# The first expert stage of a MetaFormer block: the engines' loop over images written out

### Which function is being tuned?

```python
def _L0_ffn_ref(x, gate_w, gate_b, w1, w2, w3):     # x = layer norm of the tokens
    n_experts = w1.shape[0]                         # 16; hidden width 128
    logits = jnp.einsum('bsd,de->bse', x, gate_w) + gate_b
    probs = jax.nn.softmax(logits, axis=-1)
    top_probs, top_idx = jax.lax.top_k(probs, 2)
    top_probs = top_probs / jnp.sum(top_probs, axis=-1, keepdims=True)
    dispatch = jnp.sum(jax.nn.one_hot(top_idx, n_experts, dtype=x.dtype) * top_probs[..., None], axis=-2)
    h1 = jnp.einsum('bsd,edh->bseh', x, w1)
    h2 = jnp.einsum('bsd,edh->bseh', x, w2)
    hidden = jax.nn.silu(h1) * h2
    expert_out = jnp.einsum('bseh,eho->bseo', hidden, w3)
    return jnp.einsum('bseo,bse->bso', expert_out, dispatch)
...
t = t + _L0_ffn_ref(_ln_t(t), ...)
```

### What was edited?

In the first expert stage every engine runs all 32 images written out, with constants as semaphore values. The second expert stage keeps the loop, and so do the two other stages. The instructions of an image, their order and their waits are the same in both forms.

```diff
+def one_by_one(engine, samples, body):
+
+    for i in range(samples):
+        body(i, i % 2, i // 2, i == 0, samples - 1 - i)
...
+        each_sample = over_samples if gelu else one_by_one
         block = ctx.enter_context(nc.Block())
...
-            over_samples(sp, samples, sample)
+            each_sample(sp, samples, sample)
...
-            over_samples(pool, samples, sample)
+            each_sample(pool, samples, sample)
...
-            over_samples(act, samples, sample)
+            each_sample(act, samples, sample)
...
-            over_samples(dve, samples, sample)
+            each_sample(dve, samples, sample)
...
-            over_samples(pe, samples, sample)
+            each_sample(pe, samples, sample)
```

### What did one profiled run look like?

One profiled execution on the slowest core, in us unless ns is written; L12 is line 12 of the kernel. 1 busy time (PEld: TensorE's weight loads), 2 busy tenths in 40 slices (PEclk: granted clock), 3 DMA queues, 4 the chain that ended last, 5 costly groups with the idle time before them and its releaser, 6 DMA issues. The chain is left out here.

```text
span 4055.3 us, 85812 instructions
## 1 busy us (share of the span) xinstructions
PE 3646.2 (90%) x27552; PEld 1431.0 (35%) x27552; DVE 2559.0 (63%) x4657; ACT 1845.1 (45%) x3213; POOL 1687.5 (42%) x1762
## 2 busy tenths in 40 slices
PE   6999969888889888888899589999699999999998
PEld 3555523222223223222233244444333333333333
DVE  5888857777777777777778456666444444444443
ACT  3555534333333333333344222333266666666665
POOL 4555424343333344333344323333245455454443
PEclk9999989999999999999999899999899999999999
DMA  1111134344433344433344367777333333333332
GB/s 62 54 54 54 45 104 98 87 100 100 98 92 77 83 99 100 100 78 81 92 100 98 82 111 119 118 115 116 80 85 86 86 86 86 86 86 86 84 82 58
DMA packets 244174, 355.79 MB, mean 88 GB/s; under 512 B 131248, under 2 KB 138288, under 8 KB 243376
## 3 DMA queue, kind: packets, MB, share of 16 engines
q1 hardware_dynamic: 239408, 345.65, 38.8%
q10 hardware_dynamic: 4608, 8.39, 0.8%
HBM read 308.09 MB, written 45.83 MB: 87 GB/s over the span
## 5 line engine op out<-in xcount | busy, mean ns | idle before, releaser
L331 POOL TENSOR_TENSOR F_total<-F_total,F_weighted 128x512 f32<-128x512 f32 x640 | 812.3, 1269 | 1523.4 <-DVE F_weighted L547 1025.5
L676 PE MATMUL F_h_bank<-F_xs,F_w_hi 128*128 128x512 f16 x3072 | 1184.5, 386 | 48.9 <-DVE F_hidden L526 45.4
L677 PE MATMUL F_h_bank<-F_xs,F_w_lo 128*128 128x512 f16 x3072 | 1177.2, 383 | 0.0
L687 PE MATMUL F_o_bank<-F_hidden,F_w_out 128*64 128x512 f32 x4096 | 1060.8, 618 | 91.2 <-DVE F_hidden L526 90.4
L392 ACT ACTIVATE F_silu<-F_h_bank 128x512 f32<-128x512 f32 x1024 | 611.9, 598 | 948.3 <-PE F_h_bank L677 931.6
L526 DVE TENSOR_TENSOR F_hidden<-F_silu,F_h_bank 128x512 f32<-128x512 f32 x1024 | 694.0, 684 | 425.9 <-ACT F_silu L392 302.3
L388 ACT ACTIVATE F_hidden<-F_h_bank,F_b 128x512 f32<-128x512 f32 x1024 | 645.0, 684 | 318.7 <-PE F_h_bank L677 315.0
L676 PEld LDWEIGHTS F_h_bank<-F_xs,F_w_hi 128*128 128x128 f16 x3072 | 301.0, 98 | 821.5 <-ACT F_silu L392 297.7
L1523 DVE TENSOR_TENSOR C_products<-C_y_bank,C_t 128x512 f32<-128x512 f32 x512 | 318.0, 684 | 222.3 <-PE C_y_bank L1585 222.3
L687 PEld LDWEIGHTS F_o_bank<-F_hidden,F_w_out 128*64 128x64 f32 x4096 | 227.7, 136 | 574.7 <-issue 485.1
L677 PEld LDWEIGHTS F_h_bank<-F_xs,F_w_lo 128*128 128x128 f16 x3072 | 303.0, 99 | 251.0 <-issue 10.5
(11 more groups left out here) (173 smaller groups left out, 3816.1 us busy)
## 6 DMA issues: line engine op xcount, KB each, us to landing
F_gate_bc<-gate_rows SPq DMA_DIRECT2D x768, 256.0 KB, 6.7
C_windows<-padded SPq DMA_DIRECT2D x256, 152.0 KB, 5.7
A_x_cm<-in_x SPq DMA_DIRECT2D x64, 128.0 KB, 2.7
A_x_half<-in_x SPq DMA_DIRECT2D x64, 128.0 KB, 2.7
rows<-A_out SPq DMA_DIRECT2D x32, 256.0 KB, 2.0
F_x_ln<-rows SPq DMA_DIRECT2D x32, 256.0 KB, 11.5
F_x<-rows SPq DMA_DIRECT2D x32, 256.0 KB, 4.0
rows<-F_y SPq DMA_DIRECT2D x32, 256.0 KB, 4.2
```

The costliest lines, as they stand in the source:

```text
L331: nc.gpsimd.tensor_tensor(total[:, c, :], total[:, c, :], weighted[:, k % 2, :], ALU.add).then_inc(added, 1)
L676: nc.tensor.matmul(dst, w_hi[m][:, w:w + 128], cols, start=True, stop=False)
L677: nc.tensor.matmul(dst, w_lo[m][:, w:w + 128], cols, start=False, stop=True).then_inc(h2_ready if m else h1_ready, 1)
L687: last = nc.tensor.matmul(o_bank[64 * e:64 * e + 64, g % 2, :], w_out[:, column(u), :], hidden[:, u % ring, :], start=n < 2, stop=n >= upp ...
```

### How fast was the old version?

| what | value |
|---|---|
| median of 3 runs | 4055.98 us |
| the profiled execution's own time | 4057.09 us |
| its span in the profile | 4055.3 us |
| mean granted TensorE clock | 0.973 |
| instructions | 85812 |
| busy, share of the span: TensorE / VectorE / ScalarE / GpSimd | 90% / 63% / 45% / 42% |
| first and last SiLU of the first expert stage start at | 556.0 and 2287.1 us |
| packets and MB of the instruction queues q8 and q14 | 56, 0.92 MB and 102, 0.84 MB |

### What did the forecast say?

The first expert stage's length was taken as its time per image, with TensorE fullest and VectorE close behind. The sum was 26 x (55.14 - 50.71) = 115 us off 4055.98 us, giving 3941 us, range 3928 to 3968 us.

### What happened to the run time?

The kernel now needs 2.8% less time.

The kernel takes 3941.08 us (median of 4 runs, 3939.28 to 3942.84) against 4053.44 us of the kernel before (median of 4 runs): a ratio of 0.9723, 95% interval 0.9706 to 0.974, or 112 us less. The profiled execution has a span of 3939.9 us where it had 4055.3, and the mean granted TensorE clock rose from 0.973 to 0.982. The engines do the same work.

A forecast was written before the change was run, and what follows sets the result against it.

The forecast's parts named there:

- The time per image as the ruler: First expert stage: gate-row stores come 55.14 us apart looped, 50.71 us written out; over 26 images 115 us less.
- The return's cost as VectorE's: First expert stage, loop's 12 returns: VectorE has exactly 12 issue waits, 84.5 us together; TensorE stood 3.97 us after one.
- The rest as slow clock and register arithmetic: First expert stage: slow clock after a return and register arithmetic of looped waits add the rest of the difference; unsized.
- The other stages keep their time: Stages other than the first expert stage: they keep their loops and their time.
- The way it could have gone wrong: First expert stage: fetch can't keep up with straight code; a return-like stall in every image gives 4152 us; slower 0.02.

### Why was the prediction right?

**The main cause.** At each of the loop's 12 returns VectorE stood about 7 us without a next instruction (84.5 us in all), TensorE then stood about 4 us for the tile that VectorE owed and ran for some microseconds at a low granted clock. The 12 images with a return took 7.55 us more than the others of the loop, 91 of the 114 us by which the stage became shorter. With VectorE's program alone written out, and the other four engines left in their loops, the kernel took 3951.0 us; with VectorE alone left in its loop, 4034.85 us; with all five written out, 3941.08 us; with all five looped, 4053 to 4055 us.

**The time per image as the ruler.** The prediction took the distance from one store of the gate rows to the next, 55.14 us an image inside the loop and 50.71 us in the images already written out, and multiplied the difference by 26. Right: 50.73 us were measured over those 26 images, 114.45 us less in all, and the predicted 3941 us came out as 3941.08 us. That the two agree to 0.1 us is luck: 115 us were taken off 4055.98 us, and the kernel before has a median of 4053.44 us with one run more, so 112 us were gained. The ruler worked because the kernel before held both forms of the same image side by side, under the same transfers.

**The return's cost as VectorE's.** It said that 12 issue waits of VectorE, one for each return, were the seat of the loss. Right, and the two halves of the change show it better than the trace did. In the trace one could still have thought that TensorE's own return hides under VectorE's. It doesn't, for a body of two images: with VectorE written out, the returns of the four others left no long image at all. With a body of four images it does come up: TensorE stood 3.6 to 4.6 us for its own issue at each of five returns. But VectorE stood 6.8 to 7.0 us beside it, and the five images with a return took 57.7 to 59.0 us, no more than with two images in a pass.

Why a return is dear is seen in the instruction queues. In the kernel before, VectorE stopped at 871.46 us and went on at 878.68 us. The transfers of this time are, of data (q1) from 871 to 875 us, and of code from 875 to 880 us (packets, MB, share of 16 DMA engines):

```profile
q1 hardware_dynamic: 279, 0.92, 105.0%
```

```profile
q14 instruction: 1, 0.01, 0.7%
```

No code came in the first of these stretches. The one packet of the second came at 876.04 us and took 0.6 us. It is so at all 12 returns: one packet on q14, which starts 4.2 to 4.8 us after VectorE stopped, and VectorE goes on 1.97 to 2.05 us after the packet's end. So it is the fetch of its code that VectorE waits for. All the while the DMA engines are full with the broadcast of the gates. Whether the packet would come sooner with that broadcast elsewhere was not tried, so it is open how much of the 7 us is the return's own.

The count of packets says the same. From 600 us on, the two queues carried this in the kernel before, to image 27 (2083 us), and then in the kernel with only VectorE written out, to image 29 (2089 us):

```profile
q14 instruction: 70, 0.57, 0.2%
q8 instruction: 6, 0.10, 0.0%
```

```profile
q14 instruction: 37, 0.30, 0.1%
q8 instruction: 10, 0.16, 0.0%
```

Half of q14's packets vanish with VectorE's loop, although its written-out program has to be fetched too, and over two images more. That is code brought back again at the returns. q14 isn't VectorE's alone: with the four other engines written out as well it carried 56 packets. q8 carried 49 packets up to image 27 when all five programs were written out and 6 when all were looped. It is TensorE's: 169 instructions more in TensorE's program made its packets 100 in place of 99 and left q14's at 88. So TensorE's body of two images wasn't fetched again in each pass.

The Trainium skill, Runtime: NRT & Kernel Launch, section Instruction fetch mechanics, says that a taken branch to code outside the part that the engine holds has to fetch it before the engine can go on, and that TensorE holds four times as many instructions as most others. The trace agrees with the first, with a packet of code and 7 us at each of VectorE's returns. The Trainium skill gives the sizes there, 512 instructions for most engines and 2048 for TensorE. The trace has 413 instructions of VectorE and 1001 of TensorE in a pass of two images, so by these sizes alone both bodies would fit. What an engine still holds at its return no run shows, and so it stays open why VectorE pays and TensorE doesn't.

**The rest as slow clock and register arithmetic.** The prediction put what the issue waits leave of the loss down to these two. The clock is right, and the sizes can now be given. The image with a return had TensorE 2.40 us busier at a granted clock of 0.94. The looped images without a return took 0.92 us more than written-out ones: 0.40 us of it is left when only the other four engines are looped, 0.58 us when only VectorE is, 24 us over 26 images for all five. That this is register arithmetic is likely but not shown by itself: in a pass of two images VectorE has 413 recorded instructions looped and 264 written out, and with loops of one pass, where the register is a constant, the 0.92 us are gone; but there the returns are gone too.

**The other stages keep their time.** Right for this change: the involution's products spanned 555.0 us and 555.1 us before. But the reason given, that they aren't touched, isn't enough. In three other forms of the kernel the untouched involution stage took 564.5 us (first expert stage with four images in a pass), 564.8 us (169 instructions added to TensorE's program) and 625.6 us (13 loops of one pass each).

**The way it could have gone wrong.** The prediction named a fetch that doesn't keep up with straight code, and gave 4152 us for a stall like the return's in every image. It did not come: q8 and q14 carried 187 packets together in the whole execution where they had carried 158, VectorE's issue waits of the stage are 0.3 us, and the images took 50.70 to 51.07 us to the end.

### What carries over to other kernels?

Where a kernel has some iterations written out beside its loop, measure both with a transfer that occurs once in each: the difference, times the iterations, is what unrolling gave this stage, within 1 us, and no model of the loop was needed. Look at each return for an engine that waits for nothing but its own issue, and write out that engine's program first; here one engine of five gave 104 of the 114 us. Where several engines stand at once, the profile can put a wait for code down to another engine's tile, so look at the instruction queues' packets too. After any change to the length of a program, look at the loops of the stages behind it too, since they can lose time without being edited, here up to 70 us.

### What did the runs show of the hardware that was not expected?

Branches as such were free: with 13 loops of one pass each, two images per loop, all images took 50.70 to 50.93 us, as without any loop. What cost something were returns to an earlier place, and of these only some: VectorE's, and TensorE's with four images in a pass, but not TensorE's with two.

A wait for code had one form at all 12 returns of VectorE: one packet on its instruction queue, and the next operation 1.97 to 2.05 us after the packet's end.

VectorE's return cost the same after a shift of its code by 128 instructions (84.6 us of issue waits in place of 84.5). TensorE's return doesn't behave so simply. Its involution loop returned with no issue wait over 0.3 us in the kernel before and in the written-out form, and with 51.6 us of issue waits and 54 more instruction packets in the form of the first expert stage with 13 loops of one pass. Moving TensorE's code alone by 169 instructions brought only 6.3 us of issue waits and no more packets. What decides is open: other distances and the other engines' code were not tried.
